# The regrouped neighbour maximum of a graph layer, with the messages of every third group fetched from a stored table by GpSimd

**Profiler page.** One profiled execution on the slowest core, in us unless ns is written; L12 is line 12 of the kernel. 1 busy time (PEld: TensorE's weight loads), 2 busy tenths in 40 slices (PEclk: granted clock), 3 DMA queues, 4 the chain that ended last, 5 costly groups with the idle time before them and its releaser, 6 DMA issues. The chain is left out here.

```text
span 945.2 us, 15180 instructions
## 1 busy us (share of the span) xinstructions
PE 779.0 (82%) x4964; PEld 682.7 (72%) x4965; DVE 674.1 (71%) x1369; ACT 350.7 (37%) x557; POOL 62.8 (7%) x59
## 2 busy tenths in 40 slices
PE   3777339999827999954699898799999999999994
PEld 2555339999817999953588687668987789778983
DVE  8999689999807999944489597657545755566452
ACT  1776102111200112112188686426352454425530
POOL 7000450000020000004000000000000000000000
PEclk9999659999957999985699999889999899989995
DMA  7933002333310333320500000020122011110100
GB/s 160 175 130 112 1 1 78 87 87 88 86 36 21 87 86 87 87 80 14 198 2 1 1 2 1 1 89 2 47 88 89 0 44 44 44 44 0 44 0 14
DMA packets 61888, 53.39 MB, mean 56 GB/s; under 512 B 3534, under 2 KB 58151, under 8 KB 61477
## 3 DMA queue, kind: packets, MB, share of 16 engines
q1 hardware_dynamic: 59787, 41.30, 15.3%
q10 hardware_dynamic: 628, 10.52, 3.9%
q0 software_dynamic: 1440, 1.15, 1.0%
HBM read 31.42 MB, written 21.52 MB: 56 GB/s over the span
## 5 line engine op out<-in xcount | busy, mean ns | idle before, releaser
L721 PE MATMUL psum<-src_hot,parts 125*128 125x312 f32 (+1 forms) x1320 | 210.3, 314 | 29.4 <-DVE src_hot L912 22.7
L721 PEld LDWEIGHTS psum<-src_hot,parts 125*128 125x128 f32 x1320 | 193.8, 191 | 38.6 <-issue 34.8
L912 DVE TENSOR_SCALAR src_hot<-src_all,node_col 125x626 fp32r (+1 forms) x330 | 156.2, 549 | 0.0
L786 ACT COPY rows<-psum 125x640 f32<-125x640 f32 x66 | 45.8, 694 | 238.0 <-PE psum L729 234.3
L921 DVE TENSOR_TENSOR_SCAN running<-keep_all,running,psum 128x625 f32<-128x625 f32 (+1 forms) x64 | 97.3, 1520 | 3.7 <-PE psum L721 3.6
L1806 DVE TENSOR_TENSOR hidden_lo<-hidden_row,hidden_hi 128x640 fp32r<-128x640 f32 x48 | 39.6, 826 | 67.2 <-ACT hidden_row L1720 67.0
L438 PE MATMUL psum<-onehot,dst_hot 125*125 125x500 bf16 x185 | 56.8, 392 | 26.5 <-DVE onehot L528 26.5
L1522 PE MATMUL psum<-w_hi,hidden_hi 128*128 128x256 f32 x240 | 70.6, 294 | 7.5 <-DVE hidden_lo L1806 7.5
L1720 ACT ACTIVATE hidden_hi<-psum,b_strong 128x640 fp32r<-128x640 f32 x48 | 38.2, 795 | 85.4 <-PE psum L1522 84.5
L1522 PE MATMUL psum<-w_lo,hidden_hi 128*128 128x256 f32 x240 | 67.9, 283 | 0.0
L1522 PE MATMUL psum<-w_hi,hidden_lo 128*128 128x256 f32 x240 | 67.8, 282 | 0.0
(11 more groups left out here) (265 smaller groups left out, 1424.7 us busy)
## 6 DMA issues: line engine op xcount, KB each, us to landing
max_rows<-rows SPq DMA_DIRECT2D x66, 312.5 KB
w_raw<-in_L_gnn_strong_W SPq DMA_DIRECT2D x24, 512.0 KB, 4.4
keep_all<-keep_row ACTq DMA_DIRECT2D x1, 5156.2 KB
src_all<-src_row ACTq DMA_DIRECT2D x1, 5035.4 KB
w_raw<-in_L_gnn_weak_W SPq DMA_DIRECT2D x6, 512.0 KB, 4.8
b_weak<-in_L_gnn_weak_b SPq DMA_DIRECT2D x1, 1500.0 KB
xa<-in_x SPq DMA_DIRECT2D x1, 312.5 KB
out_x<-xb SPq DMA_DIRECT2D x1, 312.5 KB
```

Source lines behind the costliest of these rows:

```text
L721: last = nc.tensor.matmul(messages(n, hi)[:, lo:hi], parts[:, part, s, :], src_hot[:, n % 2, s, lo:hi], start=k == 0, stop=k == 2 * T - 1)
L786: nc.scalar.copy(rows[:, n % 2, :, :].rearrange("p j f -> p (j f)"), turned_rows(n)).then_inc(rows_copied, 1)
L912: last = nc.vector.tensor_scalar(src_hot[:, n % 2, t, :], g.src_all[:, ds(group * N, N + 1)], g.node_col[:, t:t + 1], None, ALU.is_equal)
```

**Starting point.**

| what | value |
|---|---|
| median of 3 runs | 948.74 us (947.77 to 950.74) |
| the profiled execution's own time | 946.9 us |
| its span in the profile | 945.2 us |
| PE, DVE, ACT, POOL busy | 779.0, 674.1, 350.7, 62.8 us |
| 300 to 400 us (inside the second layer's loop) | PE 98.80, DVE 99.89 us busy, granted clock 1.00 |
| 100 to 200 us, 200 to 300 us | DVE 90.18 and 67.27 us busy, granted clock 0.83 in both |

**Task.**

```python
def _sage_pool_layer(x, src, dst, Wp, bp, Ws, Wn, b):
    h_pool = jax.nn.relu(x @ Wp.T + bp)
    msg = jnp.take(h_pool, src, axis=0)
    agg = jax.ops.segment_max(msg, dst, num_segments=N)
    deg = jax.ops.segment_sum(jnp.ones((src.shape[0],), x.dtype), dst, num_segments=N)
    h_neigh = jnp.where(deg[:, None] > 0, agg, jnp.zeros_like(agg))
    return x @ Ws.T + h_neigh @ Wn.T + b
...
h = _sage_pool_layer(inputs, src, dst, Wp1, bp1, Ws1, Wn1, b1)
h = jax.nn.relu(h)
h = _sage_pool_layer(h, src, dst, Wp2, bp2, Ws2, Wn2, b2)
...
x = _layernorm(x + _L0_gnn_ref(x, src, dst, ...))
x = _layernorm(x + _L1_gnn_ref(x, edge_index))   # segment_sum(x[col], row)
```

**Modification.**

- Every third group from the fifth on (4, 7, ... 31: ten of 33) no longer has an indicator: GpSimd fetches its 625 messages by five indirect transfers of 125 rows from a table of pooled features in DRAM, and TensorE turns them into the place of the messages. The table is stored once for each layer.
- The first layer's table and its two parts are computed in the counting block; the bias is added by a matmul and the ReLU done by ScalarE.
- Turning follows two groups behind instead of one; stores are cut in two, and the last two groups are stored with five rows side by side.
- Nodes without an edge point at a row of zeros instead of being masked. After the last group the layer goes tile by tile, and so do the sums and statistics of the layer norms of both blocks.
- Transposing the counts, preparing their logarithm (before on GpSimd, now on VectorE) and scaling by the degree lie beside the ends of the two layers.

```diff
...
+                sp.wait_ge(pool_ready, 1)
+                sp.dma_start(g.pooled_rows[0].rearrange("(t p) f -> p t f", p=P), pool_n[:, :, :]).then_inc(g.pooled_stored, 16)
+                sp.wait_ge(g.pooled_stored, 16)
...
+                act.wait_ge(x_turned, 1)
+                nc.scalar.copy(g.x_t[:, 0, :], g.wide(0)).then_inc(x_t_ready, 1)
+                act.wait_ge(pooled, 1)
+                sums = psum[0:P, 2 * 512:2 * 512 + T * D]
+                nc.scalar.activation(g.parts[:, 0, :, :].rearrange("p t f -> p (t f)"), sums, ACT.Relu)
+                nc.scalar.activation(pool_n[:, :, :].rearrange("p t f -> p (t f)"), sums, ACT.Relu).then_inc(pool_ready, 1)
...
+                pe.wait_ge(g.x_loaded, 16)
+                for t in range(T):
+                    last = nc.tensor.transpose(g.wide(0)[:, t * P:(t + 1) * P], g.xa[:, t, :], g.ident[0:P, 0:P])
+                last.then_inc(x_turned, 1)
+                pe.wait_ge(g.sage_loaded, 16 * 12)
+                pe.wait_ge(x_t_ready, 1)
+                for t in range(T):
+                    to = psum[0:P, 2 * 512 + t * D:2 * 512 + (t + 1) * D]
+                    nc.tensor.matmul(to, g.x_t[:, 0, t * P:(t + 1) * P], g.w_sage[:, 0, :], start=True, stop=False)
+                    last = nc.tensor.matmul(to, g.ones[0:1, 0:P], g.b_pool[0:1, 0, :], start=False, stop=True)
+                last.then_inc(pooled, 1)
+                clear((0, 1))
...
-                pe.wait_ge(counts_copied_v, 3)
-                pe.wait_ge(counts_copied_s, 3)
-                for s in range(T):
-                    for d in range(T):
-                        to = row_main(s)[:, d * P:(d + 1) * P] if d < 4 else row_rest(s)
-                        last = nc.tensor.transpose(to, g.count_t[:, d, s * P:(s + 1) * P], g.ident[0:P, 0:P])
-                last.then_inc(turned, 1)
...
+                dve.wait_ge(pool_ready, 1)
+                nc.vector.tensor_tensor(g.parts[:, 1, :, :], pool_n[:, :, :], g.parts[:, 0, :, :].bitcast(F32), ALU.subtract)
...
+    AHEAD = 9
+    TURN = 6
+    LAST = 6
+    WIDE_STORES = 2
+    LAG = 2
+    FETCHED = tuple(n % 3 == 1 and n > 3 for n in range(GROUPS))
+    FETCHES = tuple(n for n in range(GROUPS) if FETCHED[n])
+    HOT = GROUPS - len(FETCHES)
+    SPRAY = 112
...
+                    def fetch(n, group, i):
+                        if fetched(n):
+                            q = fetched_before(n)
+                            pe.wait_ge(g.got_ready[q % 2], (i + (q // 2 + 1 + layer * len(FETCHES) // 2)) * (16 * T))
+                            wait_past(pe, running_ready, base + group - 1)
+                            for j in range(T):
+                                last = nc.tensor.transpose(taken(n)[:, j * P:(j + 1) * P], got[q % 2][:, j, :], g.ident[0:P, 0:P])
+                            last.then_inc(messages_ready, 1)
+                            return
+                        h = hot_before(n)
+                        pe.wait_ge(hot_ready, i * (TURN - 2) + (layer * HOT + h + 1))
...
+                    def step(n, group, pair, i):
+                        fetch(n, group, i)
+                        if n >= LAG:
+                            turn(n - LAG, group - LAG)
 
                     over_groups(pe, step)
-                    turn(GROUPS - 1, GROUPS - 1)
-                    pe.wait_ge(agg_masked, layer + 1)
+                    for n in range(GROUPS - LAG, GROUPS):
+                        turn(n, n)
+                    pe.wait_ge(rows_copied, base + GROUPS)
+                    if layer == 0:
+                        turn_counts()
+                    else:
+                        spread_degree()
                     for t in range(T):
-                        last = nc.tensor.transpose(g.wide(0)[:, t * P:(t + 1) * P], agg_n[:, t, :], g.ident[0:P, 0:P])
-                    last.then_inc(agg_turned, 1)
...
+                    if layer:
+                        pe.wait_ge(count_scaled, 1)
+                    for t in range(T + 1):
+                        if t < T:
+                            pe.wait_ge(agg_fetched[t], 16 * (layer + 1))
+                            if t >= 3:
+                                pe.wait_ge(agg_ready, T * layer + t - 2)
+                            nc.tensor.transpose(agg_turned_at(t), agg_n[:, t, :], g.ident[0:P, 0:P]).then_inc(agg_turned, 1)
+                        if t:
+                            add_neighbours(layer, t - 1)
...
+                        for lo, hi in ((0, SPRAY), (SPRAY, P)):
+                            if side_by_side(group):
+                                sp.dma_start(wide_rows[ds(group, 1), lo:hi, :].rearrange("o p f -> (o p) f"),
+                                             rows[lo:hi, n % 2, :, :].rearrange("p j f -> p (j f)")).then_inc(rows_stored[n % 2], 16)
+                            else:
+                                sp.dma_start(max_rows[ds(group, 1), lo:hi, :, :].rearrange("o p j f -> (o p) j f"),
+                                             rows[lo:hi, n % 2, :, :]).then_inc(rows_stored[n % 2], 16)
...
+                    pool.wait_ge(g.pooled_stored, 16 * (layer + 1))
+                    if layer:
+                        pool.wait_ge(parts_ready, T)
+                    for n in range(GROUPS):
+                        if not fetched(n):
+                            continue
+                        q = fetched_before(n)
+                        if q >= 2:
+                            pool.wait_ge(messages_ready, GROUPS * layer + FETCHES[q - 2] + 1)
+                        elif layer:
+                            pool.wait_ge(messages_ready, GROUPS * layer)
+                        for j in range(T):
+                            pool.indirect_dma_start(out=got[q % 2][:, j, :], out_offset=None, in_=g.pooled_rows[layer],
+                                                    in_offset=bass.IndirectOffsetOnAxis(ap=g.src_index[:, n * T + j:n * T + j + 1], axis=0)).then_inc(g.got_ready[q % 2], 16)
...
                     for t in range(T):
                         pool.indirect_dma_start(out=agg_n[:, t, :], out_offset=None, in_=g.max_rows,
-                                                in_offset=bass.IndirectOffsetOnAxis(ap=g.run_end[:, t:t + 1], axis=0)).then_inc(agg_fetched, 16)
...
-                pool.tensor_copy(g.log_count[:, :, :], g.count_t[:, :, :]).then_inc(self_added, 1)
...
-                    last = pool.tensor_tensor(block_t, block_t, g.ident[0:P, 0:P], ALU.add)
...
-                pool.tensor_scalar(far[:, :, :], g.log_count[:, :, :], 0.0, -BIG, ALU.is_le, ALU.mult).then_inc(far_ready, 1)
-                pool.wait_ge(far_ready, 1)
-                pool.tensor_scalar(g.log_count[:, :, :], g.log_count[:, :, :], 1.0, None, ALU.max).then_inc(count_floored, 1)
+                                                in_offset=bass.IndirectOffsetOnAxis(ap=g.run_end[:, t:t + 1], axis=0)).then_inc(agg_fetched[t], 16)
...
+                    def step(n, group, pair, i):
+                        if not fetched(n):
+                            one_hot(n, group)
...
+                        if n >= LAG:
+                            scan(n - LAG, group - LAG)
...
-                    dve.wait_ge(agg_fetched, 16 * T * (layer + 1))
-
-                    nc.vector.tensor_tensor(agg_n[:, :, :], agg_n[:, :, :], g.some_edge[:, :].unsqueeze(2).broadcast_to([P, T, D]),
-                                            ALU.mult).then_inc(agg_masked, 1)
+                    for n in range(GROUPS - LAG, GROUPS):
+                        scan(n, n)
...
+                def floor_counts():
+
+                    chain.link(nc.vector.tensor_copy(g.log_count[:, :, :], g.count_t[:, :, :]))
+                    for t in range(T):
+                        block_t = g.log_count[:, t, t * P:(t + 1) * P]
+                        last = nc.vector.tensor_tensor(block_t, block_t, g.ident[0:P, 0:P], ALU.add)
+                    chain.link(last)
+                    chain.link(nc.vector.tensor_scalar(far[:, :, :], g.log_count[:, :, :], 0.0, -BIG, ALU.is_le, ALU.mult))
+                    nc.vector.tensor_scalar(g.log_count[:, :, :], g.log_count[:, :, :], 1.0, None, ALU.max).then_inc(count_floored, 1)
+                    chain.link(nc.vector.tensor_scalar(g.recip_deg[:, :], g.degree[:, :], 1.0, None, ALU.max))
...
-                dve.wait_ge(summed, 2)
-                sums = psum[0:P, 0:T * 512].rearrange("p (t f) -> p t f", f=512)[:, :, 0:D]
-                chain.link(nc.vector.tensor_tensor(g.res[:, :, :], sums, g.xa[:, :, :], ALU.add))
-                chain.link(g.layernorm_vector(chain, g.res, g.xa, 1))
+                for t in range(T):
+                    dve.wait_ge(summed, T + t + 1)
+                    nc.vector.tensor_tensor(g.res[:, t, :], g.bank(t)[0:P, 0:D], g.xa[:, t, :], ALU.add).then_inc(added, 1)
+                    dve.wait_ge(added, t + 1)
+                    nc.vector.bn_stats(g.ln_stats[:, t, :], g.res[:, t, :]).then_inc(stats_ready, 1)
```

(137 more changed lines are left out.)

293 lines of the change are left out of this document (164 added, 129 removed).

**Outcome.** The edit saved 7.6% of the run time.

The changed kernel takes 876.84 us (median of 4 runs, 874.33 to 879.01) against 948.92 us before: ratio 0.9238, 95% interval 0.9202 to 0.9274, so it is 72 us faster. The profiled execution has a span of 873.0 us; that of the kernel before had 945.2 us, and the 72.2 us between the two spans can be followed stage by stage.

The account below looks back on a forecast made before the run. VectorE and TensorE, both nearly always busy, were taken to bound the loop over 33 groups, and one serial chain everything outside it. Savings of 30 - 1 + 28 + 25 + 4 = 86 us gave about 862 us, range 842 to 892.

Parts of the forecast that it names:

- The start, 30 us off: From the end of counting to the first message matmul: table, transposes and logarithm preparation moved away, 30 us less.
- One us back before the counting: Ahead of the counting: the table and its two parts, now placed there, cost 1 us.
- The loops, 28 us off: Loops over 33 groups: ten per layer lose their indicator set; 23.5 us a layer possible, 14 counted, 28 in all.
- The ends, 12 and 13 us off from the first transfer of rows on: Two layers' ends, 25 and 29 us long: work running tile by tile takes 12 and 13 us off.
- The propagation, 4 us off: In the propagation after the second layer: 4 us less, beyond the savings at the layers' ends.
- The rival, GpSimd waiting out a VectorE set at each transfer: In the loops: 100 transfers at 3.8 us, GpSimd needing 375 us, kernel near 1,020 us; chance of slower 0.03.

**Why the prediction was right, and which of its terms were not.**

The prediction was 862 us, range 842 to 892: 30 us off the start, 28 off the loops, 25 off the two layers' ends and 4 off the propagation, with 1 us back before the counting. Measured were 876.84 us, inside the range, 14 us less gain than forecast.

**Main cause of the outcome.** Between the two profiled executions lie 72.2 us. The two loops lost 27.0 us, the stretch from the end of counting to the first message matmul 32.0 us, the two layers' ends 19.6 us; 9.6 us were lost ahead of and in the counting, and 3.2 us lie in the propagation and the unchanged code. The loops' gain is that of fetching every third group: with all groups built by indicator and matmul again the loops took 30.1 us more and the changed kernel 907.0 instead of 876.8 us. Of the 32.0 us, 17.0 are GpSimd's preparation of the logarithm, which held VectorE up there: with that moved alone, the old kernel's first message matmul came at 116.50 instead of 133.51 us and the kernel took 929.84 instead of 949.4 us. The other 15 us are the transposes, the table and small steps put elsewhere, read from the two traces and not run alone.

**The start, 30 us off: right.** It was 32.0 us. The reason given for part of it, VectorE slowed beside GpSimd, was tested and holds; it is worth 17.0 us. The operations of the kernel before:

```profile
112.05 10.82 POOL L850 TENSOR_SCALAR far<-log_count 125x3125 bf16<-125x3125 f32 x1
...
122.95 8.25 POOL L852 TENSOR_SCALAR log_count<-log_count 125x3125 f32<-125x3125 f32 x1
123.26 6.77 DVE L906 SCALAR_TENSOR_TENSOR parts<-pool_n,parts 125x640 fp32r<-125x640 f32 x1
```

VectorE's split that took 10.54 us (from 112.69) ended 0.4 us after the GpSimd operation of 10.82 us that had begun before it, and took 0.49 us once GpSimd was idle. The Trainium skill, SBUF — State Buffer, section "Who interferes with whom", says that the two engines share a port pair under an exclusive lock, and that against a two-port mode of VectorE whoever issues first keeps it for the whole instruction. The trace agrees for this split, though it does not say whether it ran in such a mode. The next one (L906), 6.77 instead of 0.83 us, ended 1.2 us before the GpSimd operation beside it, so there the wait was not for the whole instruction.

**One us back before the counting: mis-sized, it was 8.3 us, and the counting itself is 1.3 us longer.** The prediction took the table's new place as nearly free. But TensorE waits for the weights (idle 8.74 us, until 18.70) and then works on the table (7.2 us); ScalarE's two ReLU copies and VectorE's subtraction for the second part follow, for which VectorE sat idle for 8.90 us, and only behind the subtraction does VectorE make the first indicator rows. So counting starts at 30.03 instead of 21.69 us. More than half of the table's time is the bias: without its ten matmuls (five for each of the two tables) the first table took 2.50 us and the kernel 868.89 us. Without them counting still started 4.2 us later than in the old kernel.

**The loops, 28 us off: right in size, in part by luck.** They lost 27.0 us. The set of 2.35 us is gone from 20 groups, 47 us of VectorE, and the prediction counted only 28 of them because GpSimd might fall behind. It did not: in neither loop does the trace show TensorE waiting for a transfer, and in the first loop GpSimd waits 14.8 us for TensorE to free its two buffers. What keeps the rest back are three other things. With 18 of the 20 fetches left out the loops were 7.5 us shorter, the set fell from about 2.55 to 2.34 us and three groups from 9.49 to 9.15 us: that is the price of the transfers to VectorE. With no group fetched, the loops were 1.3 and 1.8 us longer than in the old kernel: that is the regrouping. The last 9 us are missing without any transfer too: three groups then take 1.9 us less than the old 11.04 us, not 2.35, and TensorE waits 0.7 us for a scan in them; this was not followed further.

**The ends, 12 and 13 us off from the first transfer of rows on: mis-sized.** They were 5.1 and 10.5 us. At the first layer's end the second table was mis-sized: with the bias as matmuls it runs from 240.38 to about 247.5 us on TensorE, where the old kernel needed 2.49 us for its products. Without the bias matmuls that end was 2.8 us shorter. Of the other 4 us, about 2 are ScalarE's logarithm ahead of the copies of the table, read from the trace of that run; the rest stays open. At the second layer's end VectorE's addition to the logarithm (3.41 us) now lies beside the transfers: the third transfer took 3.75 us instead of 1.19 and ended 1.06 us after that addition, and TensorE's transpose of that tile waited 1.70 us for the rows. That is about the 2.5 us missing there, though the addition was not moved alone. Not forecast were 1.6 and 2.4 us gained before the first transfer, where the last stores now land sooner.

**The propagation, 4 us off: wrong, it was 0.2 us longer from its first matmul.** Its sums and statistics by tile do save time: from the last matmul on, 3.4 us instead of 5.1. What was moved out did go too, but it lay ahead of the first matmul and is counted with the second layer's end (from the block's start it is 13.95 against 11.90 us). What failed is the sum itself, for which the prediction had no term: its 50 matmuls took 8.53 instead of 6.60 us. The stretches, of the changed kernel and then of the old one (busy time of each engine, then granted clock, DMA share and GB/s), show why:

```profile
383.53:388.00 4.47, 4.47 (x21) 4.47 (x22) 0.77 (x3) 0.00 (x0) 0.00 (x0) 0.50 0.74 228
388.00:392.06 4.06, 4.06 (x31) 3.87 (x30) 2.30 (x9) 0.00 (x0) 0.00 (x0) 0.83 1.05 390
...
452.54:459.14 6.60, 6.60 (x51) 6.42 (x50) 3.67 (x5) 0.00 (x0) 0.00 (x0) 0.85 1.07 374
```

TensorE had been idle for 5.04 us, and the first 21 matmuls ran at a granted clock of 0.50, the lower level of 1.2 GHz. Before, ten transposes (2.43 us) ran ahead of the sum and its clock was 0.85 over its 6.60 us. The clock accounts for the whole difference: 8.53 us at the mean of 0.66 over the sum are as many clock pulses as 6.60 us at 0.85. The Trainium skill, TensorE: Matmul & The Clock Gate, section "What's actually happening", describes that clock as throttled by default and released by activity; the trace agrees with the two levels and the order.

**The rival, GpSimd waiting out a VectorE set at each transfer: did not come in the loops, but its mechanism is real.** Of the 100 transfers in the loops 99 took 1.19 to 1.71 us and one 2.21, and five of them fit into the 9.49 us of three groups. The rival let a transfer wait for a whole set of 2.35 us; the set is five instructions of about 0.5 us, and the wait seen is mostly not longer than one of them. Where VectorE's instruction is 3.41 us long, at the second layer's end, a transfer does wait it out: in the changed kernel and in all three of its variants the transfer that met it took 3.07 to 3.97 us and ended 1.05 to 1.07 us after it.

**What to carry to other kernels.**

Two engines that are both full can be relieved together by giving a share of the work to a third path that is idle, here gathers from DRAM; price it by the loop with the share taken away, and leave room for what the third path costs the other two (here 7.5 us of the 37.6 us between no fetched group and fetched groups without their transfers). Work moved ahead of a stage is not free because its engine was idle there: ask which queue it stands in, what it waits for, and what stands behind it in order. A long VectorE instruction beside GpSimd's transfers is such a neighbour. A bias added by a one-row matmul can cost more than the products that it follows.

**What the runs showed of the hardware that was not expected.**

- Twenty matmul records, alternating in pairs between 128-row and 1-row weights (128 columns, fp32), took 7.2 us; the ten with 128 rows alone took 2.50 us. The granted clock was 1.00 in both.
- An indirect transfer of 125 rows of 512 bytes took GpSimd 1.19 us at best, at a distance of 1.49 us, and landed 3.2 to 5.0 us after its issue, also with stores running beside it. The loops' transfers raised VectorE's set of five operations by about 0.2 us, from 2.34 us.
- The same transfer beside a VectorE addition of two operands of 125x3125 (3.41 us) took 3.07 to 3.97 us in four runs, and ended 1.05 to 1.07 us after it each time.
